# Three buffers instead of two in the decayed-attention loop of the fourth layer stage (l3a)

### What does this kernel compute?

```python
def _L3_attn_ref(x, wq, bq, wk, bk, wv, bv, wg, bg):
    H, D = 8, 16                      # x is 32 x 128 x 128
    q = (x @ wq.T + bq).reshape(B, T, H, D)
    k = (x @ wk.T + bk).reshape(B, T, H, D)
    v = (x @ wv.T + bv).reshape(B, T, H, D)
    scores = jnp.einsum('bihd,bjhd->bhij', q, k) / math.sqrt(D)
    scores = scores * decay[None]
    out = jnp.einsum('bhij,bjhd->bihd', scores, v).reshape(B, T, E)
    gate = jax.nn.silu(x @ wg.T + bg)
    return gate * out
...
h = h + _L3_attn_ref(_layernorm(h, axis=-1), ...)
h = h + _L3_ffn_ref(_layernorm(h, axis=-1), ...)   # 16 experts, top 4, and 2 shared experts
```

### What does the change do?

With no softmax there are three score banks (the third is the second half of `ps_p`), three buffers `pr`, a value product three steps behind the scores and an output gating one step later; the gates keep one bank, so that their bias is added at k = 1 instead of k = 3. The last chunk's statistics come inside the loop, which is one step longer. The stages with softmax keep their order.

```diff
@@ -1492,7 +1492,8 @@
             xt, qt, kt = (st.sb(n, [P, 2, W]) for n in ("xt", "qt", "kt"))
             v = st.sb("v", [P, 2, G, HEADS, HD + 1])
             spread = st.sb("spread", [P, 2, HEADS, W])
-            pr = st.sb("pr", [P, 2, UNIT, P])
+            depth = 2 if softmax else 3
+            pr = st.sb("pr", [P, depth, UNIT, P])
             o, ot = st.sb("o", [P, 2, G, P]), st.sb("ot", [P, 2, W])
             if softmax:
                 mx, rz = st.sb("mx", [P, 2, UNIT]), st.sb("rz", [P, 2, HEADS])
@@ -1507,6 +1508,8 @@
                 weighted = st.sb("weighted", [P, 2, UNIT, P])
             ps_s, ps_o, ps_m = st.ps("ps_s", [P, 2, 512]), st.ps("ps_o", [P, 2, 512]), st.ps("ps_m", [P, 2, 512])
             ps_p = st.ps("ps_p", [P, 2, 512])
+            bank_s = [ps_s[:, 0, :], ps_s[:, 1, :]] + ([] if softmax else [ps_p[:, 1, :]])
+            gates = ps_p[:, 0, :]
             col_names = [n for n in (self.bq, self.bk) if n] + (list(self.affine) if self.affine else [])
             row_names = [n for n in (self.bv, self.bo, self.bg) if n]
             row = {n: rows[:, i:i + 1, :] for i, n in enumerate(row_names)}
@@ -1621,10 +1624,10 @@
                     def project_gate(c):
                         if c == 0:
                             pe.wait_ge(sem["late_in"], 16 * late_loads)
-                        if c >= 2:
-                            pe.wait_ge(sem["gate"], c - 1)
+                        if c >= 1:
+                            pe.wait_ge(sem["gate"], c)
                         for g in range(G):
-                            last = mm(ps_p[:, c % 2, P * g:P * g + P], xt[:, c % 2, P * g:P * g + P],
+                            last = mm(gates[:, P * g:P * g + P], xt[:, c % 2, P * g:P * g + P],
                                       w[self.wg][:, :], start=True, stop=True)
                         last.then_inc(sem["g_mm"], 1)
 
@@ -1633,11 +1636,11 @@
                         c, g = b // G, b % G
                         if g == 0:
                             pe.wait_ge((placed_high if half else placed_low)[c % 2], 16 * UNIT * (c // 2 + 1))
-                        if n >= 2:
-                            pe.wait_ge(sem["exp" if direct else "score_read"], n - 1)
+                        if n >= depth:
+                            pe.wait_ge(sem["exp" if direct else "score_read"], n - depth + 1)
                         if half == 0:
                             pe.wait_ge(sem["q" if softmax else "k"], c + 1)
-                        mm(ps_s[:, half, :], stationary[:, c % 2, P * g:P * g + P],
+                        mm(bank_s[n % depth], stationary[:, c % 2, P * g:P * g + P],
                            spread[:, c % 2, UNIT * half:UNIT * half + UNIT, P * g:P * g + P],
                            start=True, stop=True).then_inc(sem["score"], 1)
 
@@ -1658,7 +1661,7 @@
                         left = pt if softmax else pr
                         for j in range(UNIT):
                             head = UNIT * half + j
-                            last = mm(ps_o[:, b % 2, values * head:values * head + values], left[:, n % 2, j, :],
+                            last = mm(ps_o[:, b % 2, values * head:values * head + values], left[:, n % depth, j, :],
                                       v[:, b // G % 2, b % G, head, 0:values], start=True, stop=True)
                         last.then_inc(sem["pv"], 1)
 
@@ -1726,7 +1729,7 @@
 
                     for k in range(4):
                         ahead(0, k)
-                    lag = 3 if softmax else 2
+                    lag = 3
                     for n in range(NU + lag):
                         c, k = n // (2 * G), n % (2 * G)
                         if n < NU:
@@ -2031,7 +2034,7 @@
                         dve.wait_ge(sem["g_mm"], c + 1)
                         if c >= 1:
                             dve.wait_ge(sem["rz"], c)
-                        tt(gpre[:, :, :], bank4(ps_p[:, c % 2, :]), row[self.bg].broadcast_to((P, G, P)),
+                        tt(gpre[:, :, :], bank4(gates), row[self.bg].broadcast_to((P, G, P)),
                            ALU.add).then_inc(sem["gate"], 1)
 
                     def row_max(n):
@@ -2056,9 +2059,9 @@
 
                     def weigh(n):
                         dve.wait_ge(sem["score"], n + 1)
-                        if n >= 2:
-                            dve.wait_ge(sem["pv"], n - 1)
-                        tt(pr[:, n % 2, :, :], bank4(ps_s[:, n % 2, :]),
+                        if n >= depth:
+                            dve.wait_ge(sem["pv"], n - depth + 1)
+                        tt(pr[:, n % depth, :, :], bank4(bank_s[n % depth]),
                            decay[:, UNIT * (n % 2):UNIT * (n % 2) + UNIT, :], ALU.mult).then_inc(sem["score_read"], 1)
 
                     def normalise(b):
@@ -2111,7 +2114,7 @@
                     if route:
                         route.begin(dve)
                     copy_v(0)
-                    lag = 4 if softmax else 3
+                    lag = 4
                     for n in range(NU + lag):
                         c, k = n // (2 * G), n % (2 * G)
                         if n < NU:
@@ -2130,7 +2133,7 @@
                                     source.statistics(dve, c + 2)
                                 elif k == 5:
                                     source.scale(dve, c + 2)
-                            if self.wg and k == 3:
+                            if self.wg and k == 1:
                                 bias_gate(c)
                         m = n - lag
                         if self.sums and 0 <= n - 3 < NU:
@@ -2170,7 +2173,6 @@
                         route.tables(dve, ps_m[:, 0, :])
                         route.shares(dve)
                     elif self.shared:
-                        statistics(NCH - 1)
                         scale(NCH - 1)
                         route.place(dve, NCH - 2)
                         sh.bias(dve)
```

### What does the profiler show before the change?

How to read it: one execution, slowest core, us unless ns; L and a number is a source line. 1 busy time by engine, 2 the same in 40 slices (tenths; PEclk the granted TensorE clock), 3 DMA queues, 4 the chain that set the end, 5 groups by cost and what they waited for, 6 DMA issues and landing times. The chain is left out here.

```text
span 3242.4 us, 48872 instructions
## 1 busy us (share of the span) xinstructions
PE 2473.1 (76%) x14085; PEld 1916.8 (59%) x14085; DVE 1815.2 (56%) x5383; ACT 1264.1 (39%) x2870; POOL 1490.5 (46%) x1421
## 2 busy tenths in 40 slices
PE   0079999998988977994469968498536499989993
PEld 0056666666655767993247758266434366779993
DVE  7978879788753670116764541677547566311114
ACT  1034334243365644552436634244112132435551
POOL 4156667566540244553120235344468437615552
PEclk9999999999999978997669979699556688999997
DMA  9799900000000016772000025100036321137776
GB/s 146 138 103 121 112 1 1 10 1 11 0 4 16 27 33 196 212 213 63 9 17 16 21 79 171 34 14 7 26 90 173 97 56 52 47 97 228 220 228 167
DMA packets 299805, 264.07 MB, mean 81 GB/s; under 512 B 49210, under 2 KB 262242, under 8 KB 299363
## 3 DMA queue, kind: packets, MB, share of 16 engines
q1 hardware_dynamic: 268034, 217.90, 31.7%
q0 software_dynamic: 23360, 39.95, 3.8%
q10 hardware_dynamic: 8224, 3.99, 0.5%
HBM read 170.04 MB, written 90.33 MB: 80 GB/s over the span
## 5 line engine op out<-in xcount | busy, mean ns | idle before, releaser
L1308 PE MATMUL l0a_ps_a<-s_zb,l0a_w 128*128 128x512 f32 x512 | 244.3, 604 | 12.5 <-DVE l0a_mid L1177 12.3
L1002 POOL TENSOR_TENSOR l0a_spec<-l0a_prods 128x1024 f32<-128x1024 f32 x64 | 166.6, 2603 | 149.2 <-DVE l0a_prods L926 149.1
L2820 POOL DMA_INDIRECT returned<-l3f_ex_yout,l3f_ex_back x158 | 155.2, 982 | 65.7 <-issue 65.2
L1320 PEld LDWEIGHTS l0a_ps_o<-l0a_w,l0a_mid 128*128 128x128 f32 x1024 | 132.1, 191 | 65.9 <-issue 49.5
L2733 ACT ACTIVATE l3f_ex_mid<-l3f_ex_ps_u,l3f_ex_weights 128x256 f32<-128x256 f32 x316 | 124.0, 475 | 107.8 <-PE l3f_ex_ps_u L2690 107.8
L2750 DVE TENSOR_SCALAR l3f_ex_back<-l3f_ex_xin 128x2 int32<-128x2 f32 x79 | 13.6, 172 | 267.3 <-PE l3f_ex_ps_o L2700 267.3
L926 DVE TENSOR_TENSOR l0a_prods<-l0a_ps_a,s_kf 128x1024 f32<-128x1024 f32 x128 | 150.6, 1219 | 20.1 <-PE l0a_ps_a L836 9.7
L2700 PEld LDWEIGHTS l3f_ex_ps_o<-l3f_ex_weights,l3f_ex_mid 128*128 128x128 f32 x1264 | 153.5, 192 | 4.1
L2700 PE MATMUL l3f_ex_ps_o<-l3f_ex_weights,l3f_ex_mid 128*128 128x128 f32 x1264 | 153.8, 275 | 0.0
L2690 PE MATMUL l3f_ex_ps_u<-l3f_ex_xt,l3f_ex_weights 128*128 128x256 f32 x632 | 151.9, 384 | 0.0
L2820 POOL DMA_INDIRECT returned<-l0f_ex_yout,l0f_ex_back x128 | 125.8, 983 | 53.4 <-issue 52.9
(11 more groups left out here) (704 smaller groups left out, 6882.9 us busy)
## 6 DMA issues: line engine op xcount, KB each, us to landing
l3f_ex_weights<-in_L_ffn_packed_dram SPq DMA_DIRECT2D x79, 514.0 KB
l0f_ex_weights<-in_L_ffn_packed_dram SPq DMA_DIRECT2D x64, 514.0 KB, 3.9
slots_in<-zero SPq DMA_DIRECT2D x1, 24897.0 KB, 216.9
l1f_ex_weights<-in_L_ffn_packed_dram SPq DMA_DIRECT2D x23, 514.0 KB, 4.4
l3f_ex_xin<-slots_in SPq DMA_DIRECT2D x79, 129.0 KB, 2.3
slots_in<-zero SPq DMA_DIRECT2D x1, 8256.0 KB, 84.7
l0f_ex_xin<-slots_in SPq DMA_DIRECT2D x64, 129.0 KB, 2.2
returned<-zero SPq DMA_DIRECT2D x1, 8192.0 KB, 108.0
```

Source lines behind the costliest of these rows:

```text
L1002: nc.gpsimd.tensor_tensor(self.spec[:, k, :, :, :].rearrange("p m g n -> p m (g n)"), pairs[:, :, 0, :], pairs[:, :, 1, :], ALU.add).then_ ...
L1308: last = nc.tensor.matmul(self.ps_u[:, t, part, :], self.w1[:, col:col + P], self.xt[:, i % 2, :], start=True, stop=True)
L1320: last = nc.tensor.matmul(self.ps_o[:, i % 2, P * g:P * g + P], self.mid[:, i % 2, m, P * g:P * g + P], self.w2[:, m, :], start=(m == 0), ...
L2820: nc.gpsimd.indirect_dma_start(core.returned[0:last_row + 1, :], bass.IndirectOffsetOnAxis(back[:, k, t:t + 1], 0), yout[:, k, t, :], None ...
```

### How fast was the old version?

| | us |
|---|---|
| three timed runs | 3241.85, 3243.14, 3249.7 |
| profiled execution, its own time | 3244.2 |
| its span | 3242.4 |
| PE busy in the span | 2473.1 (76%) |
| DVE (VectorE) busy in the span | 1815.2 (56%) |
| first and last score matmul of this stage, start | 2576.8 and 2758.5 |
| last matmul of the shared experts' first layer, start | 2869.9 |

### What was expected?

TensorE was taken to set the stage's pace, busy 21.99 us of a 23 us chunk. Terms for score waits, routing chain and clock: 3243 - 4 + 4 - 3 = 3240 us, called no change, between 3224 and 3249.

### Faster or slower?

New time over old: 1.0077, so slower.

| | kernel before | changed kernel |
|---|---|---|
| timed runs, median (us) | 3241.85 (3238.95 to 3249.7, 5 runs) | 3273.64 (3260.66 to 3277.68, 5 runs) |
| ratio, 95% interval | | 1.0077 [1.0056, 1.0099] |
| profiled execution, its own time (us) | 3244.2 | 3276.69 |
| stage: first score matmul to first matmul of the shared experts (us) | 2576.8 to 2763.4: 186.6 | 2583.2 to 2794.7: 211.5 |

The changed kernel is slower by 0.8%: 25 us by the ratio, 32 us by the two medians. The profiled executions are 32.5 us apart. Of that, 24.9 us lie inside the stage; the shared experts behind it take as long as before. Another 6.4 us come ahead of the stage, where the two kernels do the same; the profiles of the experiments start the stage between 2573.4 and 2582.3 us, so this part differs from execution to execution.

The account below looks back on a forecast made before the run.

Parts of the forecast that it names:

- The waits for weighed scores go: In the stage, TensorE's waits for weighed scores (3.3 us in 138 us) should go, saving some 4 us.
- The routing chain gets longer: In each chunk, output gating at k = 5 ahead of the shift adds 0.28 + 0.29 us, 4 us in seven chunks.
- a TensorE which arrives earlier waits longer: At the turn (k = 6) TensorE already waits 3.0 us in two of six chunks; arriving earlier, it waits longer.
- As the waits mostly move rather than vanish, I count an eighth: TensorE's clock in the loop: full clock would bring back 24 us; an eighth, 3 us, was counted.
- The way to a slower time: A longer wait at the turn drops the clock for the steps behind it: 3250 us; chance of slower 0.10.

### Why the forecast of no change was wrong

**The cause.** The changed kernel is 0.8% slower because TensorE spends more of this stage at half clock: 98 of 212 us, against 52 of 186 us before. At half the speed the 46 us more cost about 23 us, and TensorE's idle time is 4.2 us longer. Together that is the growth of the stage, 25 us, within the rounding of the mean clock (0.01 of it is 2 us). The work itself, reckoned at full clock, is 148 us in both.

These are single executions, but the mean granted clock of every timed execution is on record. Over the whole kernel it is 0.8782 in the five of the changed kernel, 797 us at half clock, against 0.8834 and 0.8855 in two groups of 25 and 13 of the kernel before, 758 and 743 us. So the clock makes up 20 to 27 us of the loss there too.

What brings this about is the output gated one step later: with that undone, and the last chunk's statistics back behind the loop, the kernel took 1.0008 of the time before. And the clock is the price, not the later gating as such: with two added matmuls ahead of the wait at each turn of the routed rows (TensorE's transpose of the rows that ScalarE has normalised), and nothing of the change taken out, it took 0.9984, at a mean clock of 0.95 in the stage. More work, less time. The table has all six kernels; the waits are TensorE's at the turn.

| kernel | time | half clock, of stage (us) | waits, first six turns (us) | loop's last turn (us) |
|---|---|---|---|---|
| before | 1 | 52 of 186 | 3.0 at two | 2.4 |
| changed | 1.0077 | 98 of 212 | 12.8 at six | 0 |
| gating one step earlier again | 1.0008 | 44 of 183 | 2.9 at two | 5.4 |
| three banks and buffers alone | 0.9968 | 39 of 178 | 5.9 at five | 4.0 |
| two matmuls ahead of the turn | 0.9984 | 18 of 183 | 4.2 at four | 3.9 |
| shift ahead of the gating | 1.0041 | 89 of 202 | 8.0 at six | 0 |

The two slow kernels are the two that wait longest at the first six turns. In both the clock fell right behind the sixth turn and was still at half when TensorE came to the last one, late, so that nothing was left to wait for. That a stand at the turn makes the clock fall fits the table, but how long a stand it takes is not shown: 5.9 us at five turns came with no loss.

**The waits for weighed scores go: right, and small.** The forecast was 4 us. The scores waited 3.9 us for them over the stage of the kernel before, and no longer do. With three banks and buffers alone the kernel is faster by 0.32%, some 10 us; most of that is clock, 39 us at half against 52.

**The routing chain gets longer: right in kind, half seen.** The forecast put 0.57 us a chunk on it, for the gating ahead of the shift at k = 5. Gating one step later also lands at k = 3 ahead of the statistics. From the position matmul to the normalised rows the chain is 6.60 us, 6.06 us with the shift moved ahead of the gating, and 5.41 us with the gating one step earlier; the times go the same way, 1.0077, 1.0041 and 1.0008. That the rest of the loss hangs on the gating at k = 3 is argued from these three and was not tried by itself. The kernel before had a chain of 6.00 us, with the gate's bias (0.68 us) in that place; the change moved it out and put the gating in. So the chain's length alone doesn't set the time: at nearly the same length, 6.06 us, the kernel with three buffers is 0.4% slower. The forecast had the other half of it, that a TensorE which arrives earlier waits longer: with three buffers alone the waits at the turn are 9.8 us, against 5.4 us before.

**"As the waits mostly move rather than vanish, I count an eighth" of the clock: the step that failed.** The forecast let 3 us come back from the clock. The clock cost 23 us more. The reasoning treated a wait as the same wherever it stands, and a moved wait as neutral; it also took the longer chain at its own length, 4 us, with nothing for the clock behind it. In two chunks of the kernel before, TensorE's short waits at k = 5 were followed by a turn that was ready, and the clock came back 7 us after it fell (2658 to 2665 us, 2682 to 2689 us). In the changed kernel the wait comes at the turn, with or after the fall, and the clock stayed at half for 10 to 14 us in each of five chunks. The last fall was the dearest. From 2754 to 2798 us TensorE was busy for 44.00 of 44 us and stayed at 0.50: most of it is the last chunk, which has scores, value products and routing but no projections for a next chunk, and the clock rose only in the shared experts' 128x512 matmuls. That stretch alone costs about 22 us, nearly the whole loss; the other falls together cost little more than those of the kernel before (57 us at half clock against 52). In the kernel before the same chunk ran at full clock from 2740 to 2756 us. One execution shows this split between the chunks, the second slowest of five; the kernel's spread (3260.66 to 3277.68 us) suggests that it differs from run to run.

The Trainium skill (TensorE: Matmul & The Clock Gate, Part 1) says that "the default state is throttled, and activity releases the throttle". The added matmuls agree with it. The 44 us at half clock with TensorE busy throughout do not, if busy time is taken for activity.

**The way to a slower time was named, and mis-sized.** The forecast gave 3250 us for a longer wait at the turn that drops the clock behind it, with a chance of one in ten. That is what came, at 3274 us.

What stays open is why the clock rises in one chunk after 7 us and in another after 14. The kernel before has one of 14 us too (2706 to 2720 us), and its turn waited for nothing.

### What carries over to other kernels?

A deeper pipeline moves every consumer one step later, also those in a side chain that another engine waits for: list what now stands ahead of that chain's steps before counting the gain. Where TensorE is the pace-setter, price a wait by the clock behind it and by the work that follows, not by its own length: here 7 us of added waits at the turn came with 46 us more at half clock. Try the parts of such a change alone; here three buffers alone were faster by 0.3%, the third step of the value product gave that back, and the later gating lost 0.7%.

### What did the runs show of the hardware?

TensorE stayed at half clock for 44 us though the profile shows it busy for every one of them, on 128x512 score matmuls between 128x16 value products. The same kind of steps ran at full clock in the kernel before (2740 to 2756 us). And 14 added 128x512 matmuls, 7 x 1.96 = 13.7 us at full clock, made the changed kernel about 0.9% faster (0.9984 of the kernel before against 1.0077), as the time at half clock in the stage went from 98 to 18 us.
